# Turning k ahead of q, and exps ahead of the mix copies, in a windowed-attention kernel

## The diff under test

TensorE turns quarters 2 and 3 (k) ahead of 0 and 1 (q), GpSimd scales them in that order, and the projections of quarters 2 and 3 stand between the two pairs of transposes. The key-token transposes (`doubled`) come behind all four. ScalarE copies k, squares quarter 2, copies k, squares quarter 3, copies q twice, and only then stages the next tile and copies the key tokens; the staging for the feed-forward comes behind that. ScalarE's two exps stand ahead of the four mix copies (`place`) in place of behind them. VectorE adds the attention to the residual (`add_attention`) behind the second rotary quarter, and in rounds with no new tile where it stood. Sums, shapes and amounts of work are the same.

```diff
--- before.py
+++ after.py
@@ -126,6 +126,7 @@
         each(lambda x, y, h: dve.scalar_tensor_tensor(out=y, in0=h, scalar=1.5, in1=y, op0=ALU.add, op1=ALU.mult))
 
 
+TURNS = (2, 3, 0, 1)
 ABS_BITS = 0x7FFFFFFF
 RSQRT = 11
 
@@ -867,11 +868,16 @@
                     cur, l1, l2 = lags(t, prev, new)
                     n = it * TILES + t
                     i = t % 2
-                    if (new or t < 3) and (prev or t >= 3):
-                        wait(dve, attn_projected, n - 3)
-                        at = PAD + P * ((t - 3) % TILES)
-                        x = at_slot(slice(0, P), s if t >= 3 else before)[:, at:at + P]
-                        dve.tensor_tensor(x, x, mix[:, 0, 0:P], ALU.add).then_inc(attn_added.sem, 1)
+                    def add_attention():
+
+                        if (new or t < 3) and (prev or t >= 3):
+                            wait(dve, attn_projected, n - 3)
+                            at = PAD + P * ((t - 3) % TILES)
+                            x = at_slot(slice(0, P), s if t >= 3 else before)[:, at:at + P]
+                            dve.tensor_tensor(x, x, mix[:, 0, 0:P], ALU.add).then_inc(attn_added.sem, 1)
+
+                    if not cur:
+                        add_attention()
                     if cur:
                         wait(dve, qk_turned, n - 2)
                         for j in range(4):
@@ -887,6 +893,8 @@
                             for k in (() , (0, 1), (), (2, 3))[j]:
                                 dve.tensor_reduce(ss[:, 8 * k:8 * k + 8], sq[:, k, :].rearrange("p (h d) -> p h d", d=DH),
                                                   AX.X, ALU.add).then_inc(squares_summed.sem, 1)
+                            if j == 1:
+                                add_attention()
                         wait(dve, squares_summed, n)
 
                     cols, round = norm_columns(prev, t, cur, n, it)
@@ -1000,9 +1008,9 @@
                         wait(act, squares_summed, n - 1, j)
                         act.activation(sq[:, j, :], proj[j % 2][:, :], ACT.Square).then_inc(squared.sem, 1)
 
-                    def place_qk(j):
-                        o = (t - 1) % 2
-                        wait(act, qk_turned, n - 1, j)
+                    def place_qk(p):
+                        o, j = (t - 1) % 2, TURNS[p]
+                        wait(act, qk_turned, n - 1, p)
                         pairs = slice(4 * (j % 2), 4 * (j % 2) + 4)
                         if j < 2:
                             cp = act.activation(qT[:, pairs, :], turned[j % 2][:, :, :], ACT.Identity)
@@ -1030,7 +1038,15 @@
                             act.activation(probT[:, 4 * j:4 * j + 4, :], turned[j][:, :, :], ACT.Identity).then_inc(p_placed.sem, 1)
                     if l1:
                         place_qk(0)
+                    if cur:
+                        square(2)
+                    if l1:
                         place_qk(1)
+                    if cur:
+                        square(3)
+                    if l1:
+                        place_qk(2)
+                        place_qk(3)
                     if cur and t < TILES - 1:
                         stage(t + 1, s)
                     elif cur and following is not None:
@@ -1038,8 +1054,6 @@
                     if cur:
                         wait(act, keys_turned, n)
                         act.activation(keys[:, t, :, :].rearrange("p w d -> p (w d)"), mix[:, 1, :], ACT.Identity).then_inc(keys_placed.sem, 1)
-                        square(2)
-                        square(3)
                     if prev and t == 2:
                         wait(act, attn_added, it * TILES - 1)
                         wait(act, f_out, it - 2)
@@ -1054,9 +1068,6 @@
                         act.activation(hid[0:rows, c, :], gate_in[c][0:rows], ACT.Gelu,
                                        bias=vec[0:rows, B1_GATE + c:B1_GATE + c + 1]).then_inc(gated.sem, 1)
 
-                    if l1:
-                        place_qk(2)
-                        place_qk(3)
                     if cur or prev and t == 3:
                         cols, round = norm_columns(prev, t, cur, n, it)
                         wait(act, norm_step, round, 0)
@@ -1069,6 +1080,9 @@
                         wait(act, qk_placed, n - 1)
                         act.activation(kT[:, 1 - o, :, :, 0:WIN].rearrange("p c n t -> p (c n) t"),
                                        kT[:, o, :, :, P:].rearrange("p c n t -> p (c n) t"), ACT.Identity).then_inc(carried.sem, 1)
+                        for j in range(2):
+                            wait(act, subtracted, n - 1, j)
+                            act.activation(prob[:, 8 * j:8 * j + 8, :], prob[:, 8 * j:8 * j + 8, :], ACT.Exp).then_inc(exped.sem, 1)
                     if l2:
                         place(0)
                         place(1)
@@ -1078,10 +1092,6 @@
                     if l2:
                         place(2)
                         place(3)
-                    if l1:
-                        for j in range(2):
-                            wait(act, subtracted, n - 1, j)
-                            act.activation(prob[:, 8 * j:8 * j + 8, :], prob[:, 8 * j:8 * j + 8, :], ACT.Exp).then_inc(exped.sem, 1)
                     if prev and t == 3:
                         wait(act, f_norm_step, it - 1)
                         for k in range(TILES):
@@ -1131,7 +1141,7 @@
                         if j == 1 and (t < TILES - 1 or following is not None):
                             stage_low(t + 1)
                     wait(pool, norm_step, n)
-                    for j in range(4):
+                    for j in TURNS:
                         wait(pool, rope_summed, n, j)
                         x = qk[:, i, j, :].rearrange("p (h d) -> p h d", d=DH)
                         pool.tensor_tensor(x, x, inv[:, i, 8 * j:8 * j + 8].unsqueeze(2).to_broadcast([P, 8, DH]),
@@ -1176,12 +1186,13 @@
                         pe.matmul(proj[j % 2][:, :], x_hi[:, i, :], w_lo[:, cols], start=False, stop=False)
                         pe.matmul(proj[j % 2][:, :], x_lo[:, i, :], w_hi[:, cols], start=False, stop=True).then_inc(qk_projected.sem, 1)
 
-                    def turn_qk(j):
-                        wait(pe, normed, n - 1, j)
-                        if j >= 2:
-                            wait(pe, qk_placed, n - 1, j - 2)
+                    def turn_qk(p):
+                        j = TURNS[p]
+                        wait(pe, normed, n - 1, p)
+                        if p >= 2:
+                            wait(pe, qk_placed, n - 1, p - 2)
                         elif l2:
-                            wait(pe, p_placed, n - 2, j)
+                            wait(pe, p_placed, n - 2, p)
                         for c in range(4):
                             mm = pe.transpose(turned[j % 2][:, c, :], qk[:, (t - 1) % 2, j, P * c:P * c + P], ident[:, :])
                         mm.then_inc(qk_turned.sem, 1)
@@ -1270,6 +1281,12 @@
                         turn_qk(0)
                         turn_qk(1)
                     if cur:
+                        project(2, t)
+                        project(3, t)
+                    if l1:
+                        turn_qk(2)
+                        turn_qk(3)
+                    if cur:
                         wait(pe, tokens_doubled, n)
                         wait(pe, placed, n - 3)
                         if prev and t == 0:
@@ -1277,11 +1294,7 @@
                         for w in range(TILES):
                             mm = pe.transpose(mix[:, 1, P * w:P * w + P], doubled[:, i, w, :, :].rearrange("p r k -> p (r k)"), ident[:, :])
                         mm.then_inc(keys_turned.sem, 1)
-                        project(2, t)
-                        project(3, t)
                     if l1:
-                        turn_qk(2)
-                        turn_qk(3)
                         score(0)
                         score(1)
                     if cur and t < TILES - 1:
```

## The computation

```python
q, k = l2norm(q) * qs, l2norm(k) * ksc        # 16 heads of 64
q = q * cos * scale + rotate_half(q) * sin * scale
k = k * cos / scale + rotate_half(k) * sin / scale
sim  = einsum(q, look_back(k)) * 8            # windows of 32 queries, 64 keys
attn = softmax(where(mask, -max, sim))
x = einsum(attn, look_back(v)) @ Wo + x
x = ffn_layer(shift_tokens(x)) + x            # layer norm, W1, gelu gate, W2
```

## Where the time went without the edit

| | before |
|---|---|
| time, median of 3 runs | 4670.07 us (4667.22 to 4673.89) |
| profiled execution's own time | 4663.03 us |
| its span | 4661.2 us |
| TensorE matmul busy | 3791.3 us (81%) |
| TensorE weight load busy | 2894.4 us (62%) |
| VectorE busy | 3276.7 us (70%) |
| ScalarE busy | 2983.8 us (64%) |
| GpSimd busy | 2213.0 us (47%) |

### One profiled run, no edit

The page is one execution under the profiler, slowest core; times in us unless marked ns, Lnnn a source line. Parts: engine busy times, 40 slices in busy tenths (PEclk is TensorE's granted clock), DMA queues, the critical chain, the costliest instruction groups (busy, mean ns, idle before and its releaser), DMA issues. The chain is left out here.

```text
span 4661.2 us, 94992 instructions
## 1 busy us (share of the span) xinstructions
PE 3791.3 (81%) x32642; PEld 2894.4 (62%) x32642; DVE 3276.7 (70%) x6539; ACT 2983.8 (64%) x5852; POOL 2213.0 (47%) x2780
## 2 busy tenths in 40 slices
PE   5775888888888888888888888888888888888886
PEld 3453666666666666666666666666666666666664
DVE  7996766676676676676676676677676676677665
ACT  5563666666666666666666666666666666666665
POOL 2333545454445454445454455454455454455452
PEclk8997999999999999999999999999999999999998
DMA  1001000000000000000000000000000000000000
GB/s 45 0 0 33 21 0 0 0 1 4 22 0 0 0 1 4 22 0 0 0 1 4 22 0 0 0 1 4 22 0 0 0 1 4 3 0 0 0 0 19
DMA packets 29088, 27.30 MB, mean 6 GB/s; under 512 B 8596, under 2 KB 26306, under 8 KB 27618
## 3 DMA queue, kind: packets, MB, share of 16 engines
q1 hardware_dynamic: 28898, 24.85, 2.1%
HBM read 22.75 MB, written 2.10 MB: 5 GB/s over the span
## 5 line engine op out<-in xcount | busy, mean ns | idle before, releaser
L1130 POOL TENSOR_TENSOR b_qk<-b_qk,b_other 128x512 f32<-128x512 f32 x768 | 968.0, 1281 | 1486.8 <-DVE b_other L885 1486.8
L1137 POOL TENSOR_TENSOR b_qk<-b_qk,b_inv 128x512 f32<-128x512 f32 x768 | 776.6, 1042 | 526.8 <-DVE b_inv L923 526.8
L1227 PEld LDWEIGHTS b_mix<-b_y,b_wvo 128*128 128x128 f32 x6144 | 750.5, 203 | 129.8 <-ACT b_y L1019 125.4
L1227 PE MATMUL b_mix<-b_y,b_wvo 128*128 128x128 f32 x6144 | 786.9, 290 | 52.1 <-ACT b_y L1019 52.1
L1019 ACT ACTIVATE b_y<-b_mix 128x512 f32<-128x512 f32 x768 | 417.0, 595 | 519.0 <-PE b_mix L1197 517.8
L945 DVE TENSOR_REDUCE b_total<-b_prob 128x8 f32<-128x512 f32 x384 | 245.6, 681 | 601.1 <-ACT b_prob L1084 601.0
L1197 PE MATMUL b_mix<-b_probT,b_keys 64*128 64x256 f32 x3072 | 530.4, 407 | 156.0 <-ACT b_y L1019 150.9
L883 DVE TENSOR_TENSOR b_qk<-b_proj,b_table 128x512 f32<-128x512 f32 x768 | 525.4, 684 | 156.0 <-ACT b_sq L1001 153.3
L1197 PEld LDWEIGHTS b_mix<-b_probT,b_keys 64*128 64x128 f32 x3072 | 319.5, 186 | 343.1 <-ACT b_y L1019 261.8
L885 DVE TENSOR_TENSOR b_other<-b_proj,b_table 128x512 f32<-128x512 f32 x768 | 522.2, 680 | 0.0
L888 DVE TENSOR_REDUCE b_ss<-b_sq 128x8 f32<-128x512 f32 x768 | 486.7, 675 | 0.0
(11 more groups left out here) (218 smaller groups left out, 6410.5 us busy)
## 6 DMA issues: line engine op xcount, KB each, us to landing
b_wqk<-in_Wqkv_dram SPq DMA_DIRECT2D x6, 1024.0 KB, 5.2
b_wvT<-in_WvT_dram SPq DMA_DIRECT2D x6, 512.0 KB, 7.8
b_wo<-in_Wo_dram SPq DMA_DIRECT2D x6, 512.0 KB, 9.8
a_xin<-in_xT_dram SPq DMA_DIRECT2D x1, 2048.0 KB, 7.7
a_xtok<-in_x_dram SPq DMA_DIRECT2D x8, 256.0 KB, 6.8
out_dram<-c_tok SPq DMA_DIRECT2D x8, 256.0 KB, 2.3
b_wqk<-in_W_dram SPq DMA_DIRECT2D x6, 341.0 KB, 3.0
b_qk_scale<-in_qk_scale_dram SPq DMA_DIRECT2D x6, 128.0 KB, 5.1
```

Source lines behind the costliest of these rows:

```text
L1130: pool.tensor_tensor(qk[:, i, j, :], qk[:, i, j, :], other[:, j, :], ALU.add).then_inc(rope_summed.sem, 1)
L1137: pool.tensor_tensor(x, x, inv[:, i, 8 * j:8 * j + 8].unsqueeze(2).to_broadcast([P, 8, DH]), ALU.mult).then_inc(normed.sem, 1)
L1227: mm = pe.matmul(mix[:, 0, 0:P], wvo[:, 2 * c + h, :], y[:, c, h, :], start=(h == 0 and c == 0), stop=(h == 1 and c == PAIRS - 1))
```

## A guess before measuring

TensorE was taken as busy almost everywhere, waiting in attention tiles only for ScalarE's copies. Per sample -0.6 - 1.0 + 2.0 = +0.4 us, times 48 = +20 us, gave 4,692 us, range 4,610 to 4,760.

## Measured

Slower: a run takes 8.3% more time than it did.

| | before | after |
|---|---|---|
| time, median (lowest to highest) | 4668.65 us (4666.12 to 4673.89, 4 runs) | 5051.25 us (5050.2 to 5073.9, 4 runs) |
| profiled execution's span | 4661.2 us | 5049.9 us |
| mean granted TensorE clock over the span | 0.96 | 0.903 |
| TensorE matmul busy | 3791.3 us | 3994.1 us |
| VectorE busy | 3276.7 us | 3607.4 us |

The ratio is 1.083, 95% interval 1.0798 to 1.0861: the changed kernel is 383 us slower. Same work, yet TensorE, VectorE and GpSimd are all busier: instructions have become longer. (The changed kernel's trace lacks the records of 192 mask matmuls, some 75 us of TensorE's work; such a gap shows as idle time ahead of the scores' matmuls.)

What follows compares the result with a forecast made beforehand.

Steps and rivals of the forecast that it cites:

- The exps were put at next to nothing in an ordinary tile: Exps ahead of the mix copy, paid back by earlier scores: net 0 to -0.3 us, say -0.2, in three of four tiles.
- the scores' 0.4 us head start: Ordinary tile: staging and key copy now come behind the q copies, so the scores start only some 0.4 us sooner.
- A loss of 2.0 us in the fourth tile: Layer-norm statistics delay the subtraction; the mix copy, now behind the exps, starts near 2056.4, not 2054.27: +2.0 us TensorE idle.
- A gain of 1.0 us in the third tile: Feed-forward staging of 1.26 us moves behind the k copies, cutting TensorE's 2.75 us idle ahead of the scores: another -1.0 us.
- The earlier totals, weights and rotary quarters, and moving the add: Said to buy nothing: TensorE reaches the totals, weights and rotary quarters later anyway; moving the residual add buys nothing either.
- The way to the other side: Scores 0.9 us earlier in every tile, exps done before mix windows, fourth tile losing only 1.2 us: about 4,610 us.

## Afterwards

### Why the prediction was wrong

The main cause of the outcome is the exps ahead of the mix copies. They cost 507 us: the changed kernel takes 5051.25 us, and with the exps alone put back behind the copies 4543.72 us. By the two profiles 303 us of that is TensorE idle, waiting for the first mix copy, and 207 us is its matmuls running longer, at the lower clock behind that wait. That the wait is what takes the clock down is shown by filling it with idle matmuls: the kernel then takes 4766.15 us, the mean granted clock goes from 0.903 to 0.978, and no map is slow. The rest of the change gains 124 us.

- **The exps were put at next to nothing in an ordinary tile, net 0 to -0.3 us. This step failed.** The second tile went from 18.28 to 20.57 us. With the exps ahead in the first three tiles only, the kernel takes 4835.89 us, 292 us more than with all behind. The direct cost of the exps was about right: it was put at 2017.3 - 2016.86 = 0.44 us, and with nothing but the exps moved TensorE's wait grew by 0.52 us. (With the 0.4 us that the earlier scores were to pay back this makes 0, and not the -0.2 that went into the sum.) Two other terms were missing.
- **The missing clock.** The sum counted waits and took every matmul at its old length. TensorE's wait before the second mix windows grew from 0.68 to 1.86 us, and the map behind it from 3.84 to 5.28 us, at a mean granted clock of 0.70 where it had been 1.00, so partly at 1.2 GHz. In the changed kernel 158 of 191 maps took over 4.4 us, before 33. Those 33 were the sign in the trace of before: all are in its fourth tile, where a wait of 1.83 us stood ahead of a map of 5.40 us at a clock of 0.69, while the ordinary tile's, behind 0.68 us, took 3.84. In the other 15 fourth tiles the map took 3.84 us behind the same wait. The Trainium skill, "TensorE: Matmul & The Clock Gate", Part 1, says that the throttled state is the default and that activity releases it. The trace agrees: the clock is down (0.70) behind the wait, and with the wait filled the map takes 3.84 us in every tile.
- **The missing collision.** The prediction let the scores' 0.4 us head start (measured 0.52) reach the exps. It did not. With the later staging GpSimd sits idle for 7.64 us until it can compute x_lo (the low part of the next tile's input), so its two sums for k, which stand behind that in its list, run 2069.80 to 2072.34. They fall on a small maximum of VectorE (128x32, at 2069.98), which stands ahead of the softmax's maximum and subtraction in VectorE's list and takes 1.14 us where it had taken 202 ns in the mean. The copy so started 0.69 us later in the tile, not 0.2 us earlier. With x_lo computed behind the sums the maximum takes 0.21 us again and the kernel 4781.28 us, 270 us less. This is a part of the 507 us and not beside them: with the exps behind the copies the maximum is as long (852 ns in the mean), and the loss is gone. The Trainium skill, "SBUF — State Buffer", Who interferes with whom, says that tensor_scalar can take the port pair that VectorE shares with GpSimd, and that tensor_reduce does not on trn2. The traces agree: the reductions beside the same sums kept their 676 ns.
- **A loss of 2.0 us in the fourth tile was right in kind and too small.** Its mix copy does wait for the late subtraction, and starts 14.40 us into the tile where it had started at 11.62, 2.8 us later. The sum let the copy start as the subtraction ends (2056.37) and left out the second exp behind it, some 0.6 us; and the subtraction came no sooner (it ends 13.84 us into the tile, before 13.72), so the 0.4 us head start was not there. TensorE's wait grew by 3.28 us (1.83 to 5.11), the slow mix windows added 0.95 us, and the tile went from 29.14 to 33.33 us. With the exps behind in this tile alone 215 us come back, 4.5 us per sequence.
- **A gain of 1.0 us in the third tile was right for the order alone, and too small.** With the exps behind its mean falls from 20.27 to 17.93 us, 112 of the 124 us that the order gains. The wait of 2.75 us ahead of its scores is gone, and with it the slow scores that followed in about half of the sequences (1.82 us in place of 1.08 at 1590.91 of the trace of before). In the changed kernel the exps take that back (20.07 us).
- **The earlier totals, weights and rotary quarters, and moving the add, were put at nothing. That was nearly right.** With the exps behind, the later add is worth 14 us, 0.3%. In the changed kernel VectorE's weights are done earlier but each takes 1136 ns where it took 717, beside GpSimd's scaling; TensorE did not wait for them.
- **The way to the other side**, about 4,610 us, assumed that scores 0.9 us earlier would let the exps be done before the mix windows were. They ended at 2074.73, and the first mix windows at 2073.40. It doesn't follow from the prediction's own figures either: earlier scores bring both sooner, and it had put the exps' end (2017.3) behind that of the mix windows (2016.83). The sum of the forecast, 4670.07 + 20, is 4,690 and not 4,692, which changes nothing.

The same move in the kernel before, with none of the reordering, gave 5075.8 us: there the wait in the first and second tiles grew only from 0.68 to 1.20 us, and the map still took over 4.4 us, mostly 5.47, in 60 of the 95. How the clock weighs the waits of a tile against each other, and why the same waits are followed by a fast map in one sequence and a slow one in another, stays open. The kernel with the wait filled shows only that the clock holds when the wait is gone.

### What to carry to other kernels

Before a copy that releases the busiest engine, put nothing that waits for a longer chain, however short it is; put it behind, where its result is still in time. When a change lengthens a wait of TensorE, look in the trace for the stretches behind waits of that length and take the matmuls' durations from there, from many of them, since the clock can cost two thirds of what the wait does (here 207 and 303 us) and does not fall each time. A combined change can hide its good part: here the rest of the change was worth 2.7% and the exps' place more than took it back.

### What the hardware showed that was not expected

- The map's length comes in two groups, 3.84 us or less and 4.47 us or more, and the same wait can be followed by either. By tile, the median wait before the second mix windows, and how many of the maps behind it were slow:

| kernel | tile 1 | tile 2 | tile 3 | tile 4 |
|---|---|---|---|---|
| before | 0.68 us, 0 of 48 | 0.68, 0 of 47 | 0.09, 0 of 48 | 1.82, 33 of 48 |
| only the exps moved | 1.20, 30 | 1.20, 30 | 0.57, 1 | 4.61, 48 |
| changed, x_lo behind the sums | 0.93, 4 | 1.05, 22 | 0.55, 1 | 4.35, 48 |
| changed | 1.87, 35 | 1.86, 45 | 1.28, 30 | 5.12, 48 |
| changed, exps behind | 0.68, 0 | 0.68, 0 | 0.09, 0 | 2.31, 45 |

- Idle matmuls made the kernel faster: 1,913 of them (1,722 recorded, 402.8 us of busy time) took 285 us off.
- A 128x32 operation of VectorE went from 202 to 859 ns in the mean beside GpSimd's sums, and the 128x512 product of the weights from 717 to 1136 ns beside its scaling; the reductions beside the same sums kept their 676 ns.
